# Second attention: scores from three fp32r products of high and rest parts, and the maxima by one product of 256 columns a block

### Which function is being tuned?

```python
x = x + tanh(g_xattn[0]) * L0_xattn(layernorm(x), ctx)
x = x + tanh(g_ffn[0]) * L0_ffn(layernorm(x))
x = x + tanh(g_xattn[1]) * L1_xattn(layernorm(x), ctx)   # <- here
x = x + tanh(g_ffn[1]) * L1_ffn(layernorm(x))

def L1_xattn(query, key_and_value):
    Q, K, V = query @ Wq + bq, kv @ Wk + bk, kv @ Wv + bv
    # Q: 8 key heads x 4 groups x 16; K, V: 8 heads x 16
    scores = einsum('bhgqd,bhkd->bhgqk', Q, K) / sqrt(16)
    y = einsum('bhgqk,bhkd->bhgqd', softmax(scores), V)
    return y @ Wo + bo
```

### What does the change do?

The scores are built from three fp32r products instead of one plain fp32 product: high keys with high queries, high keys with the queries' rest, and the keys' rest with high queries. VectorE makes the rest parts `KL` and `QL` by two subtractions a tile, placed behind the first two reductions. `QR`, `KR`, `QL` and `KL` have two buffers each; `QT` and `KB` have one. The maxima lie in `nmaxT` as 16 rows of 256 columns instead of 32 of 128 (two transposes a tile instead of one), so one product of 256 columns a block adds them instead of two of 128.

```diff
-        QT = sb("QT", [P, 2, BPT, G, S])
-        QR = sb("QR", [P, BPT, G, S], F32R)
+        QT = sb("QT", [P, BPT, G, S])
+        QR, QL = sb("QR", [P, 2, BPT, G, S], F32R), sb("QL", [P, 2, BPT, G, S], F32R)
...
-        KB = sb("KB", [P, 2, BPT, KP, 2, S])
-        KR = sb("KR", [P, BPT, KP, 2, S], F32R)
+        KB = sb("KB", [P, BPT, KP, 2, S])
+        KR, KL = sb("KR", [P, 2, BPT, KP, 2, S], F32R), sb("KL", [P, 2, BPT, KP, 2, S], F32R)
...
-        nmax = sb("nmax", [P, BPT, 2, NKV])
-        nmaxT = sb("nmaxT", [P, P], F32R)
-        sel = sb("sel", [P, BPT, 2, KP, P], F32R)
+        nmax = sb("nmax", [P, 2, BPT, NKV])
+        nmaxT = sb("nmaxT", [P, G * S], F32R)
+        sel = sb("sel", [P, BPT, KP, P], F32R)
...
                 for j in range(2):
                     kp = 2 * kh + j
-                    pe.matmul(pE[kh][:, j, :], KB[:, a, b, kp, :, :].rearrange("p e s -> p (e s)"),
-                              QT[:, a, b, :, :].rearrange("p g s -> p (g s)"), start=True, stop=False,
-                              skip_group_check=True)
-                    for gp in range(2):
-                        mm = pe.matmul(pE[kh][:, j, gp * 2 * S:(gp + 1) * 2 * S], sel[:, b, gp, kp, :], nmaxT[:, :],
-                                       start=False, stop=(gp == 1), skip_group_check=True)
+                    high, low = (w[:, a, b, kp, :, :].rearrange("p e s -> p (e s)") for w in (KR, KL))
+                    q_high, q_rest = (q[:, a, b, :, :].rearrange("p g s -> p (g s)") for q in (QR, QL))
+                    for w, q in ((high, q_high), (high, q_rest), (low, q_high)):
+                        pe.matmul(pE[kh][:, j, :], w, q, start=(w is high and q is q_high), stop=False, skip_group_check=True)
+                    mm = pe.matmul(pE[kh][:, j, :], sel[:, b, kp, :], nmaxT[:, :], start=False, stop=True, skip_group_check=True)
                 mm.then_inc(keyed, 1)
...
-                    pe.transpose(pM[0][0:32, 0:2, :].rearrange("p a b -> p (a b)"), nmax[:, :, :, :].rearrange("p b g h -> p (b g h)"),
-                                 sh.ident[:, :]).then_inc(max_turned, 1)
+                    for gp in range(2):
+                        mm = pe.transpose(pM[0][0:BPT * NKV, 2 * gp:2 * gp + 2, :].rearrange("p a b -> p (a b)"),
+                                          nmax[:, gp, :, :].rearrange("p b h -> p (b h)"), sh.ident[:, :])
+                    mm.then_inc(max_turned, 1)
...
                     pe.wait_ge(max_copied, it)
+                    pe.wait_ge(k_low, it)
+                    pe.wait_ge(q_low, it)
                     scores(it - 1, o, 0, 0)
...
-                    dve.tensor_copy(nmaxT[0:32, :], pM[0][0:32, 0:2, :].rearrange("p a b -> p (a b)")).then_inc(max_copied, 1)
+                    dve.tensor_copy(nmaxT[0:BPT * NKV, :], pM[0][0:BPT * NKV, 0:4, :].rearrange("p a b -> p (a b)")).then_inc(max_copied, 1)
...
                     if live(0):
                         for gp in range(2):
                             dve.wait_ge(scored, 4 * it + 2 * b + gp + 1)
-                            dve.tensor_reduce(nmax[:, b, gp, :], pM[gp][:, :, :], AX.X, ALU.max, negate=True).then_inc(maxed, 1)
+                            dve.tensor_reduce(nmax[:, gp, b, :], pM[gp][:, :, :], AX.X, ALU.max, negate=True).then_inc(maxed, 1)
+                    if b == 0 and live(0):
+                        dve.wait_ge(k_rounded, it + 1)
+                        dve.tensor_tensor(all_keys(KL[:, a, :, :, :, :]), all_keys(KB[:, :, :, :, :]), all_keys(KR[:, a, :, :, :, :]),
+                                          ALU.subtract).then_inc(k_low, 1)
+                        dve.wait_ge(q_rounded, it + 1)
+                        dve.tensor_tensor(all_queries(QL[:, a, :, :, :]), all_queries(QT[:, :, :, :]), all_queries(QR[:, a, :, :, :]),
+                                          ALU.subtract).then_inc(q_low, 1)
                     if b == 0 and live(-2):
```

More of the change, by code:

```diff
@@ L1060, in second_attention @@
         x_turned, turned, xT_copied, cT_copied = sem("x_turned"), sem("turned"), sem("xT_copied"), sem("cT_copied")
-        kv_done, q_done, k_copied, k_spread, k_rounded, v_spread, q_copied, q_rounded = (
-            sem(n) for n in ("kv_done", "q_done", "k_copied", "k_spread", "k_rounded", "v_spread", "q_copied", "q_rounded"))
+        kv_done, q_done, k_copied, k_spread, k_rounded, k_low, v_spread, q_copied, q_rounded, q_low = (
+            sem(n) for n in ("kv_done", "q_done", "k_copied", "k_spread", "k_rounded", "k_low", "v_spread", "q_copied", "q_rounded", "q_low"))
         scored, maxed, max_turned, max_copied = sem("scored"), sem("maxed"), sem("max_turned"), sem("max_copied")
@@ L1082, in _ @@
             pool.memset(VB[:, :, :, :, :, :, :].rearrange("p a b k o e n -> p (a b k o e n)"), 0.0).then_inc(zeroed, 1)
-            pool.memset(KB[:, :, :, :, :, :].rearrange("p a b k e s -> p (a b k e s)"), 0.0).then_inc(zeroed, 1)
+            pool.memset(KB[:, :, :, :, :].rearrange("p b k e s -> p (b k e s)"), 0.0).then_inc(zeroed, 1)
             pool.wait_ge(gbo_ready, 1)
@@ L1121, in weigh, with row_scores @@
                 mm.then_inc(weighed, 1)
-            def row_scores(it, b, gp):
-                pe.matmul(pM[gp][:, :, :].rearrange("p a b -> p (a b)"), QR[:, b, 2 * gp:2 * gp + 2, :].rearrange("p g s -> p (g s)"),
-                          KR[:, b, :, :, :].rearrange("p k e s -> p (k e s)"), start=True, stop=True).then_inc(scored, 1)
+            def row_scores(it, a, b, gp):
+                pe.matmul(pM[gp][:, :, :].rearrange("p a b -> p (a b)"), QR[:, a, b, 2 * gp:2 * gp + 2, :].rearrange("p g s -> p (g s)"),
+                          KR[:, a, b, :, :, :].rearrange("p k e s -> p (k e s)"), start=True, stop=True).then_inc(scored, 1)
             def body(it, a, live, past):
@@ L1195, in body @@
                             pe.wait_ge(max_copied, it)
-                        row_scores(it, 0, 0)
-                        row_scores(it, 0, 1)
+                        row_scores(it, a, 0, 0)
+                        row_scores(it, a, 0, 1)
                 if live(-1):
@@ L1202, in body @@
                         pe.wait_ge(maxed, 4 * it + gp + 1)
-                        row_scores(it, 1, gp)
+                        row_scores(it, a, 1, gp)
             over_tiles(pe, body, 0, 2)
@@ L1251, in body @@
                     act.wait_ge(q_done, it + 1)
+                    if past(0, 1):
+                        act.wait_ge(q_low, it)
                     for g in range(G):
-                        q = act.activation(QT[:, a, :, g, :], pX[:, g, :].rearrange("p (b s) -> p b s", b=BPT), ACT.Identity, bias=bq[:, g:g + 1])
+                        q = act.activation(QT[:, :, g, :], pX[:, g, :].rearrange("p (b s) -> p b s", b=BPT), ACT.Identity, bias=bq[:, g:g + 1])
                     q.then_inc(q_copied, 1)
@@ L1272, in _ @@
             normalize(0, 0)
-            rows = BPT * 2 * NKV
-            dve.tensor_copy(sel[:, :, :, :, :].rearrange("p b g k (e s) -> p (b g k e) s", e=2),
+            rows = BPT * NKV
+            dve.tensor_copy(sel[:, :, :, :].rearrange("p b k (e s) -> p (b k e) s", e=2),
                             sh.ident[:, 0:rows].rearrange("p (n a) -> p n a", a=1).broadcast_to([P, rows, S])).then_inc(vector_set, 1)
@@ L1312, in body @@
                         keep = sh.odd[rows, :].rearrange("p (b e s) -> p b e s", b=1, s=1).broadcast_to([32, BPT, 2, S])
-                        k = dve.tensor_tensor(KB[rows, a, :, q, :, :], src, keep, ALU.mult)
+                        k = dve.tensor_tensor(KB[rows, :, q, :, :], src, keep, ALU.mult)
                     k.then_inc(k_spread, 1)
@@ L1326, in body @@
                     dve.wait_ge(k_spread, it + 1)
-                    dve.tensor_copy(KR[:, :, :, :, :].rearrange("p b k e s -> p (b k e s)"),
-                                    KB[:, a, :, :, :, :].rearrange("p b k e s -> p (b k e s)")).then_inc(k_rounded, 1)
+                    all_keys = lambda w: w.rearrange("p b k e s -> p (b k e s)")
+                    dve.tensor_copy(all_keys(KR[:, a, :, :, :, :]), all_keys(KB[:, :, :, :, :])).then_inc(k_rounded, 1)
                 if live(-2):
@@ L1335, in body @@
                     dve.wait_ge(q_copied, it + 1)
-                    dve.tensor_copy(QR[:, :, :, :].rearrange("p b g s -> p (b g s)"),
-                                    QT[:, a, :, :, :].rearrange("p b g s -> p (b g s)")).then_inc(q_rounded, 1)
+                    all_queries = lambda q: q.rearrange("p b g s -> p (b g s)")
+                    dve.tensor_copy(all_queries(QR[:, a, :, :, :]), all_queries(QT[:, :, :, :])).then_inc(q_rounded, 1)
                 for b in range(BPT):
```

### What did one profiled run look like?

How to read it: one execution, slowest core, us unless ns; L and a number is a source line. 1 busy time by engine, 2 the same in 40 slices (tenths; PEclk the granted TensorE clock), 3 DMA queues, 4 the chain that set the end, 5 groups by cost and what they waited for, 6 DMA issues and landing times. The chain is left out here.

```text
span 1042.0 us, 18183 instructions
## 1 busy us (share of the span) xinstructions
PE 828.1 (79%) x6496; PEld 611.6 (59%) x6496; DVE 739.1 (71%) x1326; ACT 595.1 (57%) x1137; POOL 186.3 (18%) x160
## 2 busy tenths in 40 slices
PE   0033799999999997299998689999999999659950
PEld 0022476666666665155655467878778778438840
DVE  4376467777777778688998667778778777554458
ACT  0642568877788777488887255554655555522210
POOL 0642242332423423000000110100101000000006
PEclk9995799999999999599999799999999999869985
DMA  8400000000000000230000000000000050000004
GB/s 331 160 1 20 21 11 22 12 11 20 10 18 13 10 1 2 79 47 1 0 0 1 21 15 17 11 21 10 10 20 10 10 109 1 1 0 1 0 1 161
DMA packets 21101, 31.49 MB, mean 30 GB/s; under 512 B 6144, under 2 KB 7296, under 8 KB 21056
## 3 DMA queue, kind: packets, MB, share of 16 engines
q1 hardware_dynamic: 20832, 30.90, 9.7%
q0 software_dynamic: 224, 0.00, 0.0%
HBM read 26.70 MB, written 4.19 MB: 30 GB/s over the span
## 5 line engine op out<-in xcount | busy, mean ns | idle before, releaser
L585 DVE TENSOR_REDUCE a_nmax<-a_pM 128x8 fp32r<-128x384 f32 x128 | 70.2, 549 | 85.1 <-PE a_pM L381 82.7
L352 POOL TENSOR_TENSOR a_VM<-a_vT,ones 32x544 f32<-32x544 f32 x64 | 85.2, 1331 | 203.9 <-DVE a_vT L624 200.3
L379 PE MATMUL a_pM<-a_KM,a_QD 128*128 128x192 f32 x512 | 114.4, 346 | 0.7 <-ACT a_E L458 0.7
L404 PEld LDWEIGHTS a_pY<-a_ET,a_VM 128*64 128x64 f32 x2176 | 72.1, 137 | 46.9 <-issue 38.2
L379 PEld LDWEIGHTS a_pM<-a_KM,a_QD 128*128 128x128 f32 x512 | 82.6, 190 | 15.7 <-issue 9.1
L458 ACT ACTIVATE a_E<-a_pM 128x384 f32<-128x384 f32 x128 | 62.6, 490 | 41.4 <-PE a_pM L388 40.4
L404 PE MATMUL a_pY<-a_ET,a_VM 128*64 128x48 f32 (+2 forms) x2176 | 85.0, 224 | 0.6 <-ACT a_yraw L483 0.6
L1104 PE MATMUL a_pE<-a_QT,a_KB 128*128 128x256 f32 x256 | 83.4, 408 | 0.5 <-DVE a_nmaxT L1293 0.5
L593 DVE STREAM_TRANSPOSE a_ET<-a_E 128x1024 f32<-128x1024 f32 x64 | 78.2, 1223 | 0.1
L1297 DVE RECIPROCAL a_rec<-a_den 128x512 f32<-128x512 f32 x16 | 53.6, 3353 | 33.4 <-ACT a_den L1226 33.4
L1090 POOL TENSOR_TENSOR x<-x,a_gbo 128x512 f32 (+1 forms) x16 | 25.0, 1560 | 248.9 <-DVE a_xn L1269 246.3
(11 more groups left out here) (272 smaller groups left out, 1925.4 us busy)
## 6 DMA issues: line engine op xcount, KB each, us to landing
a_ctx<-in_ctx SPq DMA_DIRECT2D x32, 256.0 KB
x<-in_x SPq DMA_DIRECT2D x4, 1024.0 KB, 8.9
out<-x SPq DMA_DIRECT2D x16, 256.0 KB, 2.0
w_raw_down<-in_L_ffn_w_down SPq DMA_DIRECT2D x1, 2752.0 KB, 16.3
w_raw_gate<-in_L_ffn_w_gate SPq DMA_DIRECT2D x1, 2560.0 KB, 17.8
w_raw_up<-in_L_ffn_w_up SPq DMA_DIRECT2D x1, 2560.0 KB, 15.8
f_codes<-in_L_ffn_codes SPq DMA_DIRECT2D x4, 512.0 KB, 8.7
a_wq_in<-in_L_xattn_Wq SPq DMA_DIRECT2D x1, 1024.0 KB, 5.5
```

Source lines behind the costliest of these rows:

```text
L352: pool.tensor_tensor(VM[rows, a, :, :, 0, n, :], vT[rows, :, :, :], ones, ALU.mult).then_inc(spread, 1)
L379: pe.matmul(p[:, i, :, :], QD[:, a, t, :, :].rearrange("p n t -> p (n t)"), KM[:, a, :, TB * t:TB * t + W0], start=(i == 0), stop=False, s ...
L404: mm = pe.matmul(pY[a][r // 2][rows, lo:hi], VM[:, a, j, r, :, :, :].rearrange("p e n d -> p (e n d)"), ET[:, r, at:at + hi - lo], start=( ...
L585: dve.tensor_reduce(nmax[:, m, :], pM[m % NBM][:, :, :, :].rearrange("p i r c -> p (i r) c"), AX.X, ALU.max, negate=True).then_inc(maxed, 1)
```

### What were the times without the change?

| | |
|---|---|
| median of 3 runs (lowest, highest) | 1044.33 us (1042.49, 1045.11) |
| profiled execution: its time; span of its trace | 1044.05 us; 1042.0 us |
| TensorE busy over the span | 828.1 us (79%) |
| VectorE busy | 739.1 us (71%) |
| ScalarE busy | 595.1 us (57%) |
| 650 to 700 us: TensorE, VectorE, ScalarE busy | 49.00, 37.47, 27.21 us of 50 |
| 650 to 700 us: granted TensorE clock, share of full | 1.00 |

### What happened to the run time?

Change in run time: +0.49%.

The changed kernel takes 1049.03 us (median of 12 runs, 1045.25 to 1050.72) against 1043.49 us (12 runs, 1041.66 to 1045.11): ratio 1.0049, 95% interval 1.0035 to 1.0063. It is 5.5 us slower. The profiled execution took 1049.88 us, its span is 1047.8 us.

The account below looks back on a forecast made before the run. The prediction took a loop through TensorE, VectorE and ScalarE to bound the kernel: +10 us from some 14 steady tiles and -3 us from the first and last gave +7 us, 1051 us, range 1034 to 1061.

Parts of the forecast that it names:

- TensorE's gain: Score blocks in the second attention: about 0.19 us saved a block, 1.5 us a tile of eight blocks, mostly becoming waiting.
- a loop through VectorE, TensorE and ScalarE: Second attention, steady part: output product, addition to x, context's transposes, copies, reciprocal, normalized y and rest, output product set the pace.
- TensorE's work: Rival: TensorE is the real limit, 1.5 us on 16 tiles come off whole, 24 us, 1020 us; chance of faster 0.24.
- The price of a score block: Four fp32r products of 256 columns at 0.12 us each, about 0.47 us a block, against 0.66 us before.
- The growth of the loop: Steady tiles: the loop grows about 1.0 us, about 0.3 us comes back; net +0.7 us on some 14 tiles, +10 us.
- slack: Context's transposes, waiting for the addition to x because they overwrite its PSUM tile, had about 0.5 us to spare.
- 0.3 us come back ahead of the output product: Part of TensorE's gain expected to shorten the loop just before the output product, about 0.3 us a tile.
- the addition's delay: Two subtractions, about 1.95 us, stand between first reductions and addition to x, which begins about 1.5 us later.
- The first and last tiles: Tiles of the second attention where the loop is not closed: cheaper score blocks give back about 3 us.

### Why was the prediction right in direction and near in size?

The main cause: the change puts 1.9 us of VectorE work (subtractions of 1.22 and 0.69 us) ahead of the addition to x, and that addition lies on the loop that sets the pace of a tile, while TensorE's gain of 1.5 us a tile lies almost wholly beside it. With the two subtractions alone added to the kernel before, it took 1055.3 us against 1044.1; with the new scores alone, without the subtractions, 1035.4; with both, but the subtractions behind the addition, 1039.4; with both as in the change, 1049.0.

- **That a loop through VectorE, TensorE and ScalarE, and not TensorE's work, sets the pace: right.** TensorE was busy 49.00 of 50 us before, so it looked like the limit. With its scores cheaper and the subtractions away, a tile went only from 19.11 to 18.73 us, and TensorE began to wait 0.86 us for yl, the rest part that VectorE makes for the output product. The Trainium skill, page "Perfetto Trace Analysis", section "Identifying the Most-Contended Engine", would optimize the most contended engine first, and warns that matmul busy time does not say how close TensorE is to its limit; it judges TensorE by MFU (the share of the peak arithmetic that is done) and by the busy time of its weight loads. By those loads, 39.18 us of 50 from 650 to 700 us before, TensorE was still ahead of VectorE's 37.47. So this case agrees with the warning, and not with the rule: 1.5 us a tile off that engine were worth 0.38.
- **The price of a score block: right.** A block of four fp32r products was put at 0.47 us, by halving the spacing of fp32r products of 512 columns, and came out at 0.47.
- **The growth of the loop: right in mechanism, too large.** Forecast: the addition to x starts 1.5 us later; 0.5 us of that goes into slack, since TensorE came that much later than the addition's end to the context's transposes; 0.3 us come back ahead of the output product; net +0.7 us on some 14 tiles, +10. Measured: the addition 1.21 us later, 0.47 us into slack, 0.38 us back, +0.37 us in the tile followed, and +0.35 us on twelve tiles (from the first to the thirteenth reciprocal 229.32 us before, 233.49 after), +4.2. The term that was sized too large is the addition's delay. The forecast added the instructions end to start, and the two subtractions were sized well (1.91 us measured, 1.95 forecast); but each VectorE instruction starts about 0.1 us before the one ahead of it is recorded as ended (the 1.22 us subtraction starts 1.21 us behind reductions of 1.29, the next 1.13 us behind it, the addition 0.60 us behind that one's 0.69). So the addition comes 2.94 us behind the start of the first reductions and not 3.20.
- **The first and last tiles: too large for the last, the wrong sign for the first.** Forecast: together -3 us, from the cheaper blocks. (The attention's rows run from 588.44 to 918.92 us before, further than the 605 to 905 given roughly with the profile.) In the profiled executions the way from the first normalized tile to the first reciprocal took 38.64 us before and 41.55 after, +2.9; from the thirteenth reciprocal to the last addition 61.77 and 60.83, -0.9. Without the subtractions the two took 39.02 and 58.17 us, +0.4 and -3.6: so the cheaper blocks do give back about 3 us, but with the subtractions in place little of it is left. Where the first loss comes from is only in part known. With the subtractions behind the addition, the engines' order in those first tiles is the same as in the change, because nothing is added to x there yet, and the same way took 39.09 us. So most of the 2.9 us does not follow from the order of the instructions. The granted clock differs: it fell to 0.50, the lower of its two levels (1.2 GHz), while TensorE had nothing to do for 7.44 us, and stayed there until about 598 us; with the subtractions behind the addition it fell in an idle time of 6.55 us and stayed until about 595. So the first query projection took 4.88 us against 3.74, which is 1.1 us of it. The twelve runs of the change lie in two groups, four from 1045.3 to 1046.4 us and eight from 1048.4 to 1050.7, and the profiled one is of the second; whether the first tiles part the groups is not shown.

That 1051 us came within 2 us of the measured 1049.0 is in part luck, for the two misses nearly cancelled: +10 and -3 were forecast, +4.2 and +2.0 came in the profile. What is shown by runs: that the subtractions' place costs about 10 us, that their removal turns the change into a gain of 8.7 us, and that TensorE's gain is worth 0.38 us a tile in the loop. What is only read from the trace: the slack of 0.47 us, and the loss in the first tiles.

### What carries over to other kernels?

When an engine is busy 98% of the time, still lay one round of the pipeline out as a chain of starts across all engines: an engine can be full and yet have its work beside the chain, so that a cheaper product only becomes a wait. A short instruction for one engine that helps another should stand behind the instruction that a third engine waits for: moving two subtractions behind one addition was worth 9.7 us here, with not an instruction less.

### What did the runs show of the hardware?

- A chain of fp32r products with 256 columns and a new weight load each was started every 0.12 us at a granted clock of 1.00, half the 0.23 us of 512 columns; the loads, 0.19 us each in the records, do not show in the spacing.
- The subtraction yl takes 0.69 us or 1.76, and which one goes with GpSimd. In the kernel before, thirteen tiles have GpSimd's addition of the bias running when yl starts, and yl takes 1.76 us there; the last three tiles have no such addition, and the same instruction takes 0.69 us:

```profile
863.53 1.65 POOL L1090 TENSOR_TENSOR x<-x,a_gbo 128x512 f32<-128x512 f32 x1 [17.46 <-DVE a_xn L1269]
863.97 1.76 DVE L1333 TENSOR_TENSOR a_yl<-a_yT,a_yh 128x512 fp32r<-128x512 f32 x1
...
883.18 0.69 DVE L1333 TENSOR_TENSOR a_yl<-a_yT,a_yh 128x512 fp32r<-128x512 f32 x1
```

  In the two tiles followed, yl ends about 0.55 us behind GpSimd's end (715.62 and 716.17 after; 712.29 and 712.83 before). That reads as VectorE standing still until GpSimd is done, 1.1 us a tile. The Trainium skill, page "SBUF — State Buffer", section "SBUF: two separate sides", tells of a port pair that VectorE, with two SBUF inputs, and GpSimd hold exclusively for a whole instruction; these rows agree with it. How much of the 1.1 us the loop would give back is open: TensorE waited 0.67 us for yl after the change, and no run here moved the addition away.
